# Two attention stages: the softmax inverse by logarithm, exponential and a Newton step, and another order of the work

### Which function is being tuned?

```python
def _L0_xattn_ref(v, k, q, mask, wq_w, wq_b, wk_w, wk_b, wv_w, wv_b, wo_w, wo_b):
    qh = _split_heads(q @ wq_w + wq_b, b, sq)
    kh = _split_heads(k @ wk_w + wk_b, b, sk)
    vh = _split_heads(v @ wv_w + wv_b, b, sk)
    logits = jnp.einsum('bhqd,bhkd->bhqk', qh, kh) / jnp.sqrt(jnp.float32(DEPTH))
    logits = logits + mask * NEG_BIG
    attn = jax.nn.softmax(logits, axis=-1)
    out = jnp.einsum('bhqk,bhkd->bhqd', attn, vh)
    out = out.transpose(0, 2, 1, 3).reshape(b, sq, D_MODEL)
    return out @ wo_w + wo_b
...
x = x + _L0_xattn_ref(ctx_1024, ctx_1024, _layernorm(x, axis=-1), mask_1x1xSxS2_fk1, ...)
x = x + _L0_ffn_ref(_layernorm(x, axis=-1), ...)
x = x + _L1_xattn_ref(_layernorm(x, axis=-1), ctx_1024, ctx_1024, mask_Bx1xSxS2_bk1, ...)
x = x + _L1_ffn_ref(_layernorm(x, axis=-1), ...)
```

### What does the change do?

In both attention stages VectorE's reciprocal is replaced. ScalarE takes the logarithm of the sums s and then exp(-log s), an approximate inverse r (`inverse`). VectorE refines it by a Newton step in two operations (`refine`: s*r, then (s*r - 2)*r, which is the negative inverse) and normalises with the sign turned back. One set of ScalarE's tables, loaded at the start of the stage, has all functions of it. The addition of the query bias moves from ScalarE (two operations) to VectorE (`q_out`, one operation). TensorE turns x three tiles ahead instead of two, and computes scores before it projects. In VectorE's step both maxima come first, then q, refinement and normalisation; the residual add stands after the first mask. The pipeline starts one step earlier.

```diff
@@ -361,9 +361,9 @@
         sem = lambda n: ctx.enter_context(nc.semaphore(n + tag))
         sbt = lambda n, s, d=F32: ctx.enter_context(nc.sbuf_tensor(n + tag, s, d))
         pst = lambda n, s, d=F32: ctx.enter_context(nc.psum_tensor(n + tag, s, d))
-        (padded, normed, xt_ps, xt_sb, q_ps, q_sb, scored, masked, maxed, shifted, exped, pt_ps, pt_sb,
+        (padded, logged, refined, normed, xt_ps, xt_sb, q_ps, q_sb, scored, masked, maxed, shifted, exped, pt_ps, pt_sb,
          weighed, recips, o_norm, projected, biased, added, stated) = (sem(n) for n in (
-             "padded", "normed", "xt_ps", "xt_sb", "q_ps", "q_sb", "scored", "masked", "maxed", "shifted",
+             "padded", "logged", "refined", "normed", "xt_ps", "xt_sb", "q_ps", "q_sb", "scored", "masked", "maxed", "shifted",
              "exped", "pt_ps", "pt_sb", "weighed", "recips", "o_norm", "projected", "biased", "added", "stated"))
         NS = HG * SK
         HS = NS // 2
@@ -371,6 +371,7 @@
         J = -(-len(chunks) // 4)
         pair = lambda n, s: [sbt(f"{n}{i}", s) for i in range(2)]
         xn, xt, q, ot, rc = (pair(n, [P, D]) for n in ("xn", "xt", "q", "ot", "rc"))
+        rf = sbt("rf", [P, D])
         sm = pair("sm", [P, G, NS])
         mx = pair("mx", [P, G, HG])
         pr = pair("pr", [P, G, CK * P])
@@ -479,25 +480,26 @@
             def step(t, u, has):
                 if has(0):
                     turn_p(t, u, 0)
-                if has(2):
-                    turn_x(t + 2, u)
-                if has(0):
                     turn_p(t, u, 1)
                 if has(2):
                     queries(t + 2, u)
                 if has(0):
                     turn_p(t, u, 2)
+                if has(2):
+                    scores(t + 2, u)
                 if has(-1):
                     project(t - 1, 1 - u)
-                if has(2):
-                    scores(t + 2, u)
+                if has(3):
+                    turn_x(t + 3, 1 - u)
                 if has(0):
                     weigh(t, u)
 
-            lay_out_steps(step, 3, 1)
+            lay_out_steps(step, 4, 1)
 
         @block.scalar
         def _(act):
+            act.preload_act_table_set("natural_log_exp_and_others")
+
             def norm(t, u):
                 count(act, xt_ps, t - 1)
                 act.activation(xn[u][:], X[:, t, :], ACT.Identity, scale=sb["rs"][:, t:t + 1],
@@ -507,14 +509,6 @@
                 act.wait_ge(xt_ps, t + 1)
                 count(act, q_ps, t - 1)
                 act.activation(xt[u][:], pA[:, 0:D], ACT.Copy).then_inc(xt_sb, 1)
-
-            def q_out(t, u):
-                act.wait_ge(q_ps, t + 1)
-                count(act, scored, G * (t - 1))
-                for g in range(G):
-                    last = act.activation(q[u][:, g * P:(g + 1) * P], pA[:, D + g * P:D + (g + 1) * P], ACT.Identity,
-                                          bias=bqkv[:, 0, g:g + 1])
-                last.then_inc(q_sb, 1)
 
             def exp(t, u, g):
                 act.wait_ge(shifted, G * t + g + 1)
@@ -530,24 +524,28 @@
                 act.activation(pt[u][:, lo:lo + n, :].rearrange("p n t -> p (n t)"),
                                pT[:, (J * t + j) % 2, 0:n * P], ACT.Copy).then_inc(pt_sb, 1)
 
+            def inverse(t, u):
+                act.wait_ge(weighed, t + 1)
+                act.activation(rc[u][:], pO[:, D:2 * D], ACT.Ln).then_inc(logged, 1)
+                act.wait_ge(logged, t + 1)
+                act.activation(rc[u][:], rc[u][:], ACT.Exp, scale=-1.0).then_inc(recips, 1)
+
             def step(t, u, has):
+                if has(-1):
+                    inverse(t - 1, 1 - u)
                 if has(0):
                     pt_out(t, u, 0)
-                if has(2):
-                    xt_out(t + 2, u)
-                if has(0):
                     pt_out(t, u, 1)
-                if has(2):
-                    q_out(t + 2, u)
-                if has(0):
                     pt_out(t, u, 2)
                 if has(1):
                     exp(t + 1, 1 - u, 0)
                     exp(t + 1, 1 - u, 1)
                 if has(3):
-                    norm(t + 3, 1 - u)
-
-            lay_out_steps(step, 3, 1)
+                    xt_out(t + 3, 1 - u)
+                if has(4):
+                    norm(t + 4, u)
+
+            lay_out_steps(step, 4, 1)
 
         @block.vector
         def _(dve):
@@ -565,12 +563,24 @@
                 dve.tensor_reduce(mx[u][:, g, :], sm[u][:, g, :].rearrange("p (h k) -> p h k", k=SK),
                                   AX.X, ALU.max).then_inc(maxed, 1)
 
+            def q_out(t, u):
+                dve.wait_ge(q_ps, t + 1)
+                count(dve, scored, G * (t - 1))
+                dve.tensor_tensor(q[u][:].rearrange("p (g n) -> p g n", g=G),
+                                  pA[:, D:2 * D].rearrange("p (g n) -> p g n", g=G),
+                                  bqkv[:, 0, :].rearrange("p (g a) -> p g a", a=1).broadcast_to([P, G, P]),
+                                  ALU.add).then_inc(q_sb, 1)
+
+            def refine(t, u):
+                dve.wait_ge(recips, t + 1)
+                dve.tensor_tensor(rf[:], pO[:, D:2 * D], rc[u][:], ALU.mult).then_inc(refined, 1)
+                dve.wait_ge(refined, 2 * t + 1)
+                dve.scalar_tensor_tensor(rc[u][:], rf[:], -2.0, rc[u][:], ALU.add, ALU.mult).then_inc(refined, 1)
+
             def normalise(t, u):
-                dve.wait_ge(weighed, t + 1)
-                dve.reciprocal(rc[u][:], pO[:, D:2 * D]).then_inc(recips, 1)
                 count(dve, projected, t - 1)
-                dve.wait_ge(recips, t + 1)
-                dve.tensor_tensor(ot[u][:], pO[:, 0:D], rc[u][:], ALU.mult).then_inc(o_norm, 1)
+                dve.wait_ge(refined, 2 * t + 2)
+                dve.scalar_tensor_tensor(ot[u][:], pO[:, 0:D], -1.0, rc[u][:], ALU.mult, ALU.mult).then_inc(o_norm, 1)
 
             def add(t):
                 dve.wait_ge(projected, t + 1)
@@ -589,19 +599,22 @@
                 if has(1):
                     largest(t + 1, 1 - u, 0)
                     largest(t + 1, 1 - u, 1)
+                if has(2):
+                    q_out(t + 2, u)
                 if has(-1):
+                    refine(t - 1, 1 - u)
                     normalise(t - 1, 1 - u)
-                    add(t - 1)
                 if has(2):
                     mask(t + 2, u, 0)
                 if has(-1):
+                    add(t - 1)
                     stats(t - 1, 1 - u)
                 if has(2):
                     mask(t + 2, u, 1)
                 if has(-1):
                     gather(t - 1, 1 - u)
 
-            lay_out_steps(step, 3, 1)
+            lay_out_steps(step, 4, 1)
 
 
 def moe_phase(nc, sb):
```

### What did one profiled run look like?

How to read it: one execution, slowest core, us unless ns; L and a number is a source line. 1 busy time by engine, 2 the same in 40 slices (tenths; PEclk the granted TensorE clock), 3 DMA queues, 4 the chain that set the end, 5 groups by cost and what they waited for, 6 DMA issues and landing times. The chain is left out here.

```text
span 1197.7 us, 24813 instructions
## 1 busy us (share of the span) xinstructions
PE 1024.8 (86%) x9211; PEld 795.3 (66%) x9226; DVE 855.8 (71%) x1867; ACT 560.2 (47%) x1104; POOL 491.8 (41%) x494
## 2 busy tenths in 40 slices
PE   0779999999479999999999977999999967888886
PEld 0657776777368888888888865777777743444443
DVE  0747777777666666676676575777777756888886
ACT  0245555555343333333333244555555535777775
POOL 0134444444213322332233322444444427999991
PEclk9969999999779999999999997999999987999999
DMA  9300000000000000000000040000000000000000
GB/s 322 60 1 2 2 2 2 2 2 2 1 1 1 0 0 0 0 0 0 0 0 0 1 137 1 2 2 2 2 2 2 2 1 1 23 24 25 23 23 27
DMA packets 19420, 20.97 MB, mean 18 GB/s; under 512 B 6528, under 2 KB 17920, under 8 KB 19072
## 3 DMA queue, kind: packets, MB, share of 16 engines
q1 hardware_dynamic: 17712, 19.12, 5.2%
q10 hardware_dynamic: 1616, 0.58, 0.3%
HBM read 15.51 MB, written 4.19 MB: 16 GB/s over the span
## 5 line engine op out<-in xcount | busy, mean ns | idle before, releaser
L398 POOL TENSOR_TENSOR sm_a<-sm_a,mx_a 128x616 f32<-128x616 f32 x128 | 153.2, 1218 | 282.2 <-DVE mx_a L565 282.2
L666 POOL TENSOR_TENSOR hl_f<-hf_f,hh_f 128x512 fp32r<-128x512 f32 x80 | 103.6, 1295 | 262.4 <-ACT hh_f L790 262.4
L530 ACT ACTIVATE pt_a<-pT_a 128x512 f32<-128x512 f32 (+1 forms) x192 | 101.0, 528 | 175.7 <-PE pT_a L453 175.5
L558 DVE TENSOR_TENSOR sm_a<-pS_a,mask 128x616 f32<-128x616 f32 x128 | 101.1, 791 | 43.8 <-PE pS_a L439 43.8
L689 PE MATMUL pGU_f<-xh_f,wgh_f 128*128 (+1 forms) x320 | 128.7, 402 | 0.0
L785 ACT ACTIVATE sg_f<-pGU_f 128x512 f32<-128x512 f32 x80 | 47.9, 599 | 170.1 <-PE pGU_f L691 170.0
L691 PE MATMUL pGU_f<-xh_f,wgl_f 128*128 (+1 forms) x320 | 125.3, 392 | 0.0
L690 PE MATMUL pGU_f<-xl_f,wgh_f 128*128 (+1 forms) x320 | 125.3, 392 | 0.0
L896 DVE TENSOR_TENSOR hf_f<-pGU_f,sg_f 128x512 f32<-128x512 f32 x80 | 55.4, 692 | 90.7 <-ACT sg_f L785 90.7
L906 DVE SCALAR_TENSOR_TENSOR x<-pD_f,coef_f,x 128x256 f32 (+1 forms) x256 | 106.2, 477 | 18.3 <-PE pD_f L728 16.8
L570 DVE RECIPROCAL rc_a<-pO_a 128x256 f32<-128x256 f32 x64 | 111.9, 1748 | 8.6 <-PE pO_a L467 8.6
(11 more groups left out here) (182 smaller groups left out, 2273.8 us busy)
## 6 DMA issues: line engine op xcount, KB each, us to landing
x<-x_in SPq DMA_DIRECT2D x4, 1024.0 KB, 14.0
out_x<-x SPq DMA_DIRECT2D x32, 128.0 KB, 1.7
gu<-gu_in SPq DMA_DIRECT2D x1, 2560.0 KB, 15.5
aw<-aw_in SPq DMA_DIRECT2D x2, 1024.0 KB, 11.6
w<-w_in SPq DMA_DIRECT2D x2, 1024.0 KB, 6.5
dn<-dn_in SPq DMA_DIRECT2D x1, 1280.0 KB, 14.6
b<-b_in SPq DMA_DIRECT2D x1, 512.0 KB, 9.4
g<-g_in SPq DMA_DIRECT2D x1, 512.0 KB, 10.2
```

The costliest lines, as they stand in the source:

```text
L398: pool.tensor_tensor(heads, heads, mx[u][:, g, :].rearrange("p (h a) -> p h a", a=1).broadcast_to([P, HG, SK]), ALU.subtract).then_inc(shi ...
L530: act.activation(pt[u][:, lo:lo + n, :].rearrange("p n t -> p (n t)"), pT[:, (J * t + j) % 2, 0:n * P], ACT.Copy).then_inc(pt_sb, 1)
L558: dve.tensor_tensor(sm[u][:, g, :].rearrange("p (b h k) -> p b h k", b=2, k=SK), pS[:, 2 * g:2 * g + 2, 0:HS].rearrange("p b (h k) -> p b ...
L666: pool.tensor_tensor(hl[u][:], hf[u][:], f32(hh[u][:]), ALU.subtract).then_inc(hl_ok, 1)
```

### How fast was the old version?

| | |
|---|---|
| median of 3 runs | 1197.51 us (1196.0 to 1198.68) |
| the profiled execution's own time | 1199.42 us |
| its span | 1197.7 us |
| TensorE matmul busy | 1024.8 us (86%) |
| VectorE busy | 855.8 us (71%) |
| ScalarE busy | 560.2 us (47%) |
| GpSimd busy | 491.8 us (41%) |
| `L570` VectorE reciprocal of 128x256, 64 times | 111.9 us, 1748 ns each |
| `L515` ScalarE, q with its bias, 2 of 128x128 | 0.63 us a tile |

### Faster or slower?

| | before | after |
|---|---|---|
| median | 1198.23 us (5 runs) | 1204.78 us (1204.29 to 1205.24, 5 runs) |
| span of the profiled execution | 1197.7 us | 1203.5 us |

A forecast was written before the change was run, and what follows sets the result against it. TensorE and VectorE were taken to bind the attention stages in one serial loop: 1.16 + 0.45 + 1.5 + 1.7 + 1.88 + 1.0 = 7.7 us a tile, 0.2 above 7.45, 13 us over 64 tiles. Forecast 1211 us, range 1196 to 1222.

The forecast's parts named there:

- One serial ring through TensorE and VectorE: Attention stages: the new order makes one serial loop through both engines, 7.7 us a tile, some 0.2 above 7.45.
- TensorE's three waits: In each tile's loop TensorE waits three times: for q, for the normalised tile and for the add.
- 1.16 for the queries: TensorE, first term of the tile sum: the queries end 1.16 us after their start.
- 1.0 for two groups of transposes: TensorE, last term: two groups of transposes at 0.50 us each until the next queries.
- 1.95 for q addition, refinement and normalising with the hand-over: VectorE: bias addition 0.45 us with the hand-over, then refining twice and normalising, 1.5 us.
- 1.7 for projection and add: TensorE then VectorE: projection and add follow normalising in 1.7 us: 0.06, 1.13, 0.04, 0.42, 0.06.
- 1.88 for the weighing: TensorE: the single pO lets the weighing start after the add; 1.88 us to the next transposes.
- Refinement and normalising at three times 0.42 us with 0.1 between: VectorE, after the bias: three operations of 0.42 us with about 0.1 between them, 1.5 us.
- half a microsecond: VectorE: losing the 1.75 us reciprocal for three operations of about 0.42 us each makes it lighter by this much.
- Logarithm and exponential off the loop, ScalarE with room: ScalarE has room; both operations end about 1.0 us after the weighing, well ahead of the queries, so off the loop.
- The reciprocal is half hidden from TensorE: VectorE's 1.75 us reciprocal before the change: TensorE turns, multiplies and copies under it.
- The other side that the prediction named: VectorE's small operations hide under 1.3 us of scores; TensorE loses one wait: 7.2 us a tile, 1181 us; faster 0.19.

### Why was the prediction right in its direction and twice too large in its size?

**The main cause.** The change is two changes with opposite effects. The new inverse, put alone into the old order of work, took the kernel from 1198.1 to 1177.1 us. The new order of work then gave back 27.7 us. Built up in steps: with the new inverse, computing scores before the projection took it from 1177.1 to 1257.1 us; turning x a step earlier, with ScalarE's order to match, brings it to 1199.8; q on VectorE, ahead of the refinement, adds 5.0 to 1204.8. These are steps in this order of building and not prices that hold in any order. On this path the exchange of scores and projection is the part that costs, and turning x earlier mends most of it. In the old order TensorE projected while ScalarE copied q, and computed scores while VectorE added the residual; exchanged, it waits for both, and a tile grows from 7.08 to 8.43 us. That the exchange would also cost with x turned a step earlier is not shown: the changed kernel with the projection ahead of the scores again wasn't run. Nor was the old order with x turned earlier.

**One serial ring through TensorE and VectorE: right.** The prediction had the tile time as a sum of queries, q addition, refinement, normalising, projection, add, weighing and transposes. That is the ring in the trace, without a gap of more than 0.05 us at a hand-over between the engines. The wait for xt is gone, and TensorE's three waits came as forecast: 0.30 us for q, 0.20 for the normalised tile, 0.30 for the add. With the first operation of the refinement (the product s*r, 0.42 us) moved out of the ring, into a wait of VectorE, and the work unchanged, the kernel took 1188.5 us and a tile 7.26. The same move got the second operation clear of an addition on GpSimd, which by itself is worth 0.19 us a tile, as a kernel without that addition showed. More than 0.27 us couldn't be gained, as the projection then waits for the scores that TensorE issues ahead of it.

**The size: 7.7 us a tile forecast, 7.54 measured.** The terms were 1.16 for the queries, now 1.06 (227.82 to the modelled end 228.88); 1.0 for two groups of transposes, now 0.93; 1.95 for q addition, refinement and normalising with the hand-over, now 1.97; 1.7 for projection and add, now 1.69; 1.88 for the weighing, now 1.89. The missing 0.15 us lies in the first two: the prediction took TensorE's durations from a step in which it had just waited for xt and had its transposes in between. With x turned elsewhere and xt long there, the two groups and the queries run on without a stop. The queries take 1.16 us in every kernel here in which they have just waited for xt, and 1.06 in every one in which they haven't. On a difference of 0.09 us a tile, 0.15 is much: 1211 forecast, 1204.8 measured, +13 against +6.6 us. The forecast's own sum is 7.69, 0.24 above 7.45 and worth 15 us; it was rounded to 0.2 before it was multiplied, which by luck brought it nearer.

**Refinement and normalising at three times 0.42 us with 0.1 between: the sum right, its parts not.** The operations start closer together than forecast (0.35 us from the start of q to that of the product), and the second refinement operation takes 0.61 us, not 0.42, because GpSimd adds the output bias in that moment. Without that addition the kernel took 1193.1 us. The two errors cancelled, and that is luck: each alone is worth some 12 us. VectorE got lighter by 18.8 us over 64 tiles, or 0.29 us each, instead of half a microsecond, and the 0.19 us of this wait are most of what is missing.

**Logarithm and exponential off the loop, ScalarE with room: right.** They take 0.38 and 0.42 us and end 1.05 us before VectorE's q addition and 1.4 us before the product, which needs them.

**"The reciprocal is half hidden from TensorE": the step left unpriced.** The prediction used it only to say that removing 1.75 us brings less than 1.75. (Of the work it named under the reciprocal, the copies are ScalarE's and not TensorE's.) It didn't ask what the removal brings in the old order, and so told nothing of where the loss arises. There the normalised tile was ready 0.86 us sooner after VectorE began on it, TensorE no longer waited for it, and a tile took 7.08 us instead of 7.45. The other side that the prediction named, VectorE's small operations hidden under the scores and 7.2 us a tile, is about what the kernel with the product ahead of q reached (7.26 us, 1188.5 us in all). But that is still 11.4 us slower than the new inverse in the old order.

**The refinement beside GpSimd.** In the changed kernel's first tile the second operation starts after GpSimd's addition has ended, in the next one under it (timeline, changed kernel):

```profile
85.92 0.72 POOL L405 TENSOR_TENSOR x<-x,bo 128x256 f32<-128x256 f32 x1
...
86.75 0.43 DVE L578 SCALAR_TENSOR_TENSOR rc_a<-rf_a,rc_a 128x256 f32<-128x256 f32 x1
...
93.63 0.73 POOL L405 TENSOR_TENSOR x<-x,bo 128x256 f32<-128x256 f32 x1
...
94.03 0.61 DVE L578 SCALAR_TENSOR_TENSOR rc_a<-rf_a,rc_a 128x256 f32<-128x256 f32 x1
```

0.43 and 0.61 us for the same instruction. In the last tiles of the stage, where no q precedes it, it falls under the subtractions:

```profile
302.38 2.39 POOL L399 TENSOR_TENSOR sm_a<-sm_a,mx_a 128x616 f32<-128x616 f32 x2 [4.46 <-DVE mx_a L563]
...
303.77 1.28 DVE L578 SCALAR_TENSOR_TENSOR rc_a<-rf_a,rc_a 128x256 f32<-128x256 f32 x1
```

1.28 us. With the whole refinement moved ahead of q that is the median of the 64 tiles, and the kernel takes 1225.3 us. So the place of q in front of the refinement also keeps the second operation clear of the subtractions.

### What carries over to other kernels?

Price a new operation apart from a new order of work: here a gain of 21 us lay hidden in a loss of 7. Where one PSUM buffer ties two engines together, write the ring of hand-overs as a sum and ask of each neighbouring pair what fills the wait; work that is independent of the ring (here the scores) belongs on TensorE where VectorE holds the ring (under the add), and work of the ring goes early, unless it meets another engine there: the product alone ahead of q brought 16.3 us, both refinement operations ahead of q cost 20.5. Before an operation with two SBUF operands is put on VectorE, see what GpSimd does at that moment.

### What did the runs show of the hardware?

A VectorE instruction with two SBUF operands and a GpSimd instruction on SBUF held each other up in these traces, and the wait is recorded as a part of the duration. `scalar_tensor_tensor` of 128x256 float32 on SBUF takes 0.41 to 0.43 us alone, 0.61 us when it starts under the tail of GpSimd's 128x256 addition, and 1.28 us when it starts under its 128x616 subtraction; the same operation with one operand in PSUM (the normalising one) and the product took 0.41 to 0.43 us throughout. The two records overlap a little: the operation's last 0.42 us begin 0.13 us before GpSimd's recorded end in both cases (229.90 against 230.03, and 227.81 against 227.94 with the whole refinement ahead of q). It goes both ways: GpSimd's 0.73 us addition was recorded with 0.95 us where VectorE came first by 0.05 us. The Trainium skill, page "SBUF — State Buffer", section "Who interferes with whom", states that a VectorE instruction with two SBUF inputs contends with a GpSimd instruction that reads SBUF. The Trainium skill, same page, section "SBUF: two separate sides", states that whichever of the two starts first gets the shared port pair for its whole instruction while the other blocks. The traces agree with both but for the 0.13 us of overlap. The kernel with the new inverse in the old order shows that between two GpSimd instructions in a row VectorE can get in (0.43 us for its operation, 2.57 instead of 2.39 us for GpSimd's pair).
